# Another order of the row panels in the last step of a fused graph normalisation kernel

### What does this kernel compute?

```python
def _L0_gnn_ref(h, adj, I, lambda_):
    lambda_max = 1.0 + jax.nn.relu(lambda_)
    alpha = (2.0 * lambda_max - 2.0) / lambda_max
    beta = 2.0 / lambda_max
    Ak = alpha * I + beta * adj
    row_sum = Ak.sum(axis=1)
    d_inv_sqrt = jnp.power(row_sum, -0.5)
    d_inv_sqrt = jnp.where(jnp.isinf(d_inv_sqrt), 0.0, d_inv_sqrt)
    A = d_inv_sqrt[:, None] * Ak * d_inv_sqrt[None, :]
    return A @ h
x = _layernorm(x + _L0_gnn_ref(x, adj, eye, lambda_), axis=-1)
```

### What was edited?

The rows of the last step are sorted by a written list. The first five (5, 6, 11, 12, 13) keep their places, rows 14 and 15 move behind rows 4 and 0, and row 7, with four blocks, comes last instead of row 10. `stage` copies a resident bank into the place of row 5 or 6 in `acc`; since the resident rows no longer stand one after the other, it now looks up the row that used the same place before it, and waits until that one is turned.

```diff
-FIRST_FINAL = (5, 6)
+FINAL_ORDER = (5, 6, 11, 12, 13, 4, 14, 0, 15, 8, 10, 1, 2, 9, 3, 7)
...
         if row == np_:
-            again.sort(key=lambda x: (x.r not in FIRST_FINAL, x.r < np_ - RESIDENT, x.r))
+            again.sort(key=lambda x: FINAL_ORDER.index(x.r))
...
             def stage(x):
-                act.wait_ge(transposed, x.resident + 1)
+                former = next((e for e, v in enumerate(final_items) if v.resident == x.resident - 2), x.resident)
+                act.wait_ge(transposed, former + 1)
                 act.wait_ge(multiplied, 2 * x.blocks[-1].m + 2)
                 nc.scalar.activation(panel(x.r), bank(x), ACT.Copy).then_inc(staged, 1)
```

### Where does the old version spend its time?

The page is one execution under the profiler, slowest core; times in us unless marked ns, Lnnn a source line. Parts: engine busy times, 40 slices in busy tenths (PEclk is TensorE's granted clock), DMA queues, the critical chain, the costliest instruction groups (busy, mean ns, idle before and its releaser), DMA issues.

```text
span 935.0 us, 8776 instructions
## 1 busy us (share of the span) xinstructions
PE 819.5 (88%) x2756; PEld 506.8 (54%) x2756; DVE 633.4 (68%) x930; ACT 501.6 (54%) x618; POOL 109.9 (12%) x119
## 2 busy tenths in 40 slices
PE   0077797798798898999999999999999999999995
PEld 0033242243354464555656657576867777777774
DVE  0421521521644566574979899997979999999997
ACT  6353043033063280626363737378888777689872
POOL 2000000000000000000000000001010131335533
PEclk9999999999999999999999999999999999999998
DMA  8999999999999999999999999999999999998961
GB/s 361 421 421 421 422 420 422 420 420 421 422 418 421 422 420 421 420 421 421 422 420 420 408 422 411 423 381 422 418 421 420 421 418 418 405 396 306 373 243 45
DMA packets 56492, 372.82 MB, mean 399 GB/s; under 512 B 6400, under 2 KB 6400, under 8 KB 12544
## 3 DMA queue, kind: packets, MB, share of 16 engines
q1 hardware_dynamic: 56448, 372.27, 97.0%
HBM read 368.05 MB, written 4.19 MB: 398 GB/s over the span
## 4 chain that ended last, share of the span: by engine, by line
PE 49%; DMA 29%; DVE 15%; issue 3%; ACT 2%; SPq 1%; POOL 1%; POOLq 0%; DVEq 0%; ACTq 0%
DMA slot<-adj_dram 25%; PE prod L658 14%; DVE slot_r L757 9%; PE resident L658 8%; PE prod L671 6%; PE prod L673 6%; PE prod L675 6%; DMA slot<-flat_dram 4%; PE resident L671 3%; PE resident L673 3%; PE resident L675 3%; DVE acc L765 1%; DVE slot L839 1%; SPq L614 1%; DVE part L845 1%
## 5 line engine op out<-in xcount | busy, mean ns | idle before, releaser
L974 ACT ACTIVATE hi<-slot 128x1024 fp32r<-128x1024 f32 x218 | 221.9, 1050 | 165.2 <-DMA slot<-adj_dram 128.1
L757 DVE TENSOR_TENSOR slot_r<-slot,hi 128x1024 fp32r<-128x1024 f32 x218 | 260.1, 1226 | 59.0 <-ACT hi L974 58.4
L658 PE MATMUL prod<-slot,y 128*128 128x512 f32 x568 | 257.9, 600 | 28.3 <-DMA slot<-adj_dram 24.7
L983 ACT ACTIVATE slot<-slot 128x2048 f32<-128x2048 f32 (+3 forms) x122 | 172.2, 1413 | 154.1 <-DMA slot<-flat_dram 154.0
L658 PEld LDWEIGHTS prod<-slot,y 128*128 128x128 f32 x568 | 106.9, 191 | 158.0 <-issue 151.0
L765 DVE TENSOR_TENSOR acc<-acc,prod 128x512 f32<-128x512 f32 x151 | 101.5, 680 | 98.1 <-PE prod L658 94.2
L658 PE MATMUL resident<-slot,y 128*128 128x512 f32 x320 | 145.8, 596 | 21.0 <-DMA slot<-adj_dram 21.0
L673 PE MATMUL prod<-slot_r,y_hi 128*128 128x512 f32 x340 | 135.0, 397 | 0.0
L671 PE MATMUL prod<-hi,y_hi 128*128 128x512 f32 x288 | 124.9, 434 | 1.6 <-DVE slot_r L757 0.9
L675 PE MATMUL prod<-hi,y_lo 128*128 128x512 f32 x288 | 112.8, 392 | 0.0
L658 PEld LDWEIGHTS resident<-slot,y 128*128 128x128 f32 x320 | 58.7, 190 | 92.7 <-issue 91.2
(11 more groups left out here) (94 smaller groups left out, 756.5 us busy)
## 6 DMA issues: line engine op xcount, KB each, us to landing
slot<-adj_dram SPq DMA_DIRECT2D x256, 1024.0 KB, 15.1
slot<-flat_dram SPq DMA_DIRECT2D x87, 1024.0 KB, 13.7
y<-x_dram SPq DMA_DIRECT2D x16, 256.0 KB, 7.4
slot<-x_dram SPq DMA_DIRECT2D x16, 256.0 KB, 11.0
out_dram<-slot SPq DMA_DIRECT2D x16, 256.0 KB, 9.1
lam_sb<-lam_dram SPq DMA_DIRECT2D x1, 0.5 KB, 2.8
```

Of the source, the lines that this page charges most:

```text
L658: mm = pe.matmul(bank(x), y[:, p, k * D:(k + 1) * D], slots[b.slot][:, k * W:(k + 1) * W], start=(begins and done == 1), stop=(last and do ...
L757: nc.vector.tensor_tensor(slots_r[b.slot][:, cols], slots[b.slot][:, cols], hi_part(n, F32), ALU.subtract).then_inc(lo_ready, 1)
L974: nc.scalar.activation(hi_part(n), slots[b.slot][:, h * HALF:(h + 1) * HALF], ACT.Copy).then_inc(hi_ready, 1)
L983: ins = nc.scalar.activation(part_of, part_of, ACT.Copy, accum_out=flat_sum[:, b.r % 2, k, j:j + 1])
```

### What were the times without the change?

| | |
|---|---|
| time, median of 3 runs | 936.7 us |
| profiled execution: time, span | 936.84 us, 935.0 us |
| PE busy in the span | 819.5 us (88%) |
| DVE busy | 633.4 us (68%) |
| ACT busy | 501.6 us (54%) |
| POOL busy | 109.9 us (12%) |
| DMA | 372.82 MB, mean 399 GB/s |

### What was predicted before the run?

The prediction took TensorE and VectorE, both nearly full, to set the pace in the changed part, not loads. From 936.7 us it took 2.35 at the end and 0.75 for spreading short rows: 933.6 us, range 931.0 to 936.3.

### Did it help?

The kernel needs nearly the same time, 0.17% less.

The kernel takes 935.36 us after the change (median of 20 runs, 935.21 to 935.61) against 936.93 us before (median of 20, 936.48 to 937.39): ratio 0.9983, 95% interval 0.9977 to 0.9990. That is 1.57 us, about half of the 3.1 us that were forecast. The profiled execution took 935.48 us with a span of 933.7 us.

The account below looks back on a forecast made before the run.

Parts of the forecast that it names:

- 2.35 us at the end: End of the last step: with four blocks in the last row, the last gather follows PE's last product, moving from 925.84 to about 923.5.
- 0.75 us in the middle of the last step: Last step before its end: spreading the short rows shortens waits for splits and scales, winning perhaps 0.75 us.
- everything after the last gather as unchanged: After the last gather: turn, statistics, power and scaling of the last row take as long as before, no gain counted.
- cannot remove work from either engine: Last step, TensorE and VectorE: the reorder keeps the same blocks, gathers and panel statistics, so no work is removed.
- the counter-case: Rows 14 and 15 apart: splits run dry twice, about 2 us each, 937.6 us; 938.5 with more plain halves; slower: chance 0.10.

### Why was the prediction right in its direction and half wrong in its size?

The forecast was 933.6 us as the sum of two gains: 2.35 us at the end and 0.75 us in the middle of the last step. Measured were 935.36 us, inside the range of 931.0 to 936.3, with a gain of 1.57 us instead of 3.1. That is 0.17%; a gain of over 0.2% had been given a chance of 0.73, and a time within 0.2% of before one of 0.17. The range was 5.3 us wide, wide enough to hold a middle of the wrong sign, and some luck helped: the last turn became 0.38 us shorter, which no term of the sum held.

**Main cause: the end, as forecast.** The last row before had only two blocks, so the turn of the row ahead of it (TensorE's transposes of that row's panel) stood behind the very last product, and VectorE did that row's statistics between PE's end and the last gather (the addition of the last row's sums to `acc`). With a longer last row the statistics (2.3 us) run while PE still multiplies: the gather starts 0.11 us behind PE's end instead of 2.38 us, a gain of 2.27 us where 2.35 had been reckoned. Two runs show it: the changed kernel with this one turn put back behind the last product took 937.89 us, 1.17 us more than the 936.72 of the kernel before, timed with it; the order of before with rows 9 and 10 alone exchanged, so that the last row has three blocks, took 934.50 us, 2.22 us less than that kernel. By the first the end is worth 2.7 us (1.57 + 1.17), by the second 2.2 us, and both hold the shorter last turn as well.

**A part of it that was not forecast: the last turn itself.** I took everything after the last gather as unchanged. In fact the last turn took 1.13 us before and 0.75 us after, at a granted clock of 0.50 (1.2 GHz) and 1.00 (2.4 GHz). PE's timeline of the kernel before, where PE had stood still for 3.11 us ahead of it:

```profile
926.55 1.13 PE L705 MATMUL prod<-ident,acc 128*128 128x128 f32 x4 [3.11 <-DVE acc L765]
```

Windows around the last turn, first of the kernel before (the clock is the third number from the end):

```profile
926.50:927.70 1.20, 1.13 (x4) 0.73 (x4) 0.00 (x0) 0.00 (x0) 1.12 (x2) 0.50 0.00 0
```

then of the kernel after, where it had stood still for 0.85 us:

```profile
925.50:926.40 0.90, 0.75 (x4) 0.56 (x4) 0.06 (x2) 0.50 (x2) 0.29 (x2) 1.00 0.00 0
```

The changed kernel with that one turn put back behind the last product showed it again, with 3.11 us of rest ahead of the turn:

```profile
927.50:928.80 1.30, 1.13 (x4) 0.73 (x4) 0.08 (x2) 0.00 (x0) 1.19 (x3) 0.50 0.00 0
```

The Trainium skill, page "TensorE: Matmul & The Clock Gate", Part 1 (The HAM clock gate), says that the array's clock has two states, 1.2 GHz and 2.4 GHz, and that activity releases the throttle. The 0.50 and 1.00 of these windows agree with the two states; these rows show the clock lower after a rest, and none of them shows its release.

**The step that failed: "spreading the short rows can win perhaps 0.75 us".** The middle lost 1.04 us instead: PE's last product with the turn ahead of it ended at 923.46 before and at 924.73 after, of which 0.23 us were there ahead of the changed rows. I had looked at the sum of PE's stops before (2.5 us) as a reserve to win from, and not at what new stops the order makes. ScalarE works in the order of its program: its copy of row 14's bank has to wait until PE has finished that row (4.12 us), and all splits behind it wait too. The Trainium skill states the queue's order in "TensorE: Matmul & The Clock Gate", section "Architectural detail: the array is 16× 32×32, not 1× 128×128": the queues of ScalarE and VectorE are strictly first in, first out. The trace agrees: the next split started at 846.61, right behind the copy of 846.10, and DVE had idled 1.36 us for it. With the copies of rows 14 and 15 alone issued one block later the kernel took 933.86 us, 1.29 us more gain than the change, and PE's stop of 1.10 us at 853.65 was gone. So the loss of the middle comes from these copies, and by the traces from row 14's, whose stop cost 1.33 us. With it out of the way the middle was 0.41 us shorter than before the change, so the reserve was not empty; but the old order with later copies was not run, and how much of the 0.41 us the spacing won stays open.

**A term that the sum put at nothing: more plain work.** The reorder "cannot remove work from either engine", but it could add some, and only the counter-case reckoned with that, at 0.9 us. The plan of splits follows the order, and chose one plain half more. PE's L658 matmuls from 820 us on, first before, then after:

```profile
L658 PE MATMUL prod<-slot,y 128*128 128x512 f32 x16 | 7.5, 592 | 0.0
```

```profile
L658 PE MATMUL prod<-slot,y 128*128 128x512 f32 x20 | 9.4, 592 | 0.0
```

Four plain matmuls take 1.72 us in the chain of the kernel before, the six split ones in their place 6 x 0.233 = 1.40 us, so about 0.3 us of PE; this size is an estimate from these rows and was not run alone.

**The counter-case that I named was right in kind and wrong in its price.** It said that the copies of rows 14 and 15, apart between long rows, would run the splits dry. They do, but I gave them two stops of 2 us, and the trace has one, which cost 1.33 us; I also held it for the unlikely side, while it came together with the gain of the end. Its reading was off as well: of the 4.0 us that copies waited before, 3.04 were row 13's, which does not move; the copies of rows 14 and 15 waited 0.95 us before and 7.83 us after. And putting rows 14 and 15 back together behind row 13 does not win the loss back: 935.46 us, since then the statistics of rows 13, 14 and 15 crowd VectorE and PE stops for 1.57 us at a place where it had none.

### What carries over to other kernels?

When work trails behind a loop by a count of pieces, look at what the last group's length leaves behind the last piece: a last group no longer than the lag (two blocks here, with a lag of two) puts the trailing work of the group before it on the path, and a longer one hides it. An engine that feeds others in the order of its program should not meet a long wait while they run short of what it makes: issue such a copy one piece later, with the next pieces already ahead of it. Two engines that are both about 97% busy, as TensorE and VectorE were here from 820 to 920 us, still lose time by order alone, so count the stops a new order makes, not only those it may remove.

### What did the runs show of the hardware that was not expected?

A stop of PE cost more than its idle time: 1.33 us for a wait listed with 1.10. Without the stop the first matmul behind it started 0.24 us ahead of the end of the turn before it, and with the stop this overlap was lost. The four transposes of the last turn took 1.13 us at a granted clock of 0.50 and 0.75 us at 1.00; the 3.11 us of rest ahead of them cost the clock, 0.85 us did not.
